# Cross-attention layer on one core: another timetable for the side work, and the side bank released after ScalarE's first pass

## The chip, the core and the metric

The kernel runs on one core of a Trainium2 chip. The metric is the device time of one execution in microseconds, as the median of several runs. The profile is of one such execution, with its own time beside it. The cores' engines are named PE (TensorE; PEld its weight loads), DVE (VectorE), ACT (ScalarE), POOL (GpSimd) and SP (SyncE, here the queue that issues DMAs).

## What is computed

For 16 batches, with x of 512 rows and a context of 1601 rows, both 256 wide, 16 heads of 16 and a feed-forward width of 1024, all in float32:

```python
qn = _layer_norm(Q, ln_q_g, ln_q_b)
q = (qn @ Wq + bq)    # 16 heads
k = (KV @ Wk + bk)
v = (KV @ Wv + bv)
scores = jnp.einsum('bhqd,bhkd->bhqk', q, k) / jnp.sqrt(jnp.float32(DH))
attn = jax.nn.softmax(scores, axis=-1)
ctx = jnp.einsum('bhqk,bhkd->bhqd', attn, v)
x = Q + (ctx @ Wo + bo)
h = _layer_norm(x, ln_ff_g, ln_ff_b)
ff = jax.nn.silu(h @ W1 + b1) @ W2 + b2
return x + ff
```

## The kernel before, in words

**Quarters, tiles, units.** Each batch is worked off in four quarters of four heads. A quarter has 13 tiles of 128 keys (the last has 65), and a tile has two units: in an even unit the scores of the first two heads are made, in an odd one those of the other two. Per unit PE makes two score products (`make_scores`, L1177, three bf16 parts of q and k stacked to 99 rows) into half of the four banks `scores`, and ACT takes their Exp (L817, 1024 wide) into `probs`. In the odd unit PE multiplies the tile before with v (`multiply_v`, L1196, four float32 products that run side by side) into `o_ps`.

**The ring of row products.** Before a quarter's Exp the maxima over all keys must be known, so PE makes the same products the other way round, queries in partitions (`make_rows`, L1162), and DVE takes a maximum over each (`read_rows`, L970). They go through the two banks of `rows_ps` in turn: `make_rows` waits for `rows_read` of the product two before. There are 52 in a quarter, four to a tile, made one quarter ahead, or two quarters from unit 20 on; every thirteenth consists of four products of 65 columns. At unit 19 DVE negates the maxima and splits them (`negate_maxima`), and at unit 22 PE turns them (`turn`, L1102), ACT copies them and SP places them beside q.

**Side work.** Everything else that PE does goes through one bank, `side`, in steps. A step is a group of products with one read of the bank behind it. For the next batch: `ctx` (transposes of the context, L1099), `k` (chunks 0 to 3 of 512, the last of 65, L1108), `x` (transposes of the normalised x), `q`, and `v` (L1116), the last three kinds and k per half s of the heads. For the batch before: `wo` (output projection, L1120, per half hf of the queries), `h` (transposes), `w1` (L1127, four steps per half), `w2` (L1130). ACT reads the bank after the Exp of the step's last unit (`side_step`): one copy for ctx, turn and v, one pass for x, two for h; for k and q two passes, the value itself to `whole` and its first bf16 part to `k_parts`; for w1 four, a half and a tanh for each of two blocks. After the last pass the semaphore `side_read` goes up, and the first product of the next step waits for it. DVE reads the bank for wo and w2 (`add_step`, L875), after the unit's row products, and after wo it takes the moments in three stages over three units (`sum_moments`); POOL then normalises (L600 to L605). POOL also splits k and q into three parts (`read_parts`), waiting for `side_read`, and scales the attention's output to `attT`, which wo needs.

**Who sets the order.** It is written by hand: `PREPARE` and `FINISH` list for each quarter the steps as (first unit, last unit, kind, argument), `PREPARED` the batch and half which they are for. `products_at` spreads the products of a step evenly over its units. `plan` then lays the row products between: it sums the costs of a tile's work by `COST` and puts one row product at every quarter of the sum. All engines walk the same lists, so a step's place holds for each.

```python
while placed < per_tile and done * per_tile >= (placed + MAX_PHASE) * sum(costs):
    tile[u].append(("max", slot))
```

SP fills the stacks of the next quarters in one queue: `fill_stacks(b + 1, 0)` in quarter 2 with 48 copies out of `k_parts` and `q_parts` and `repeat`, `fill_stacks(b, 1)` in quarter 0. The k step of chunk 0 waits on ACT until `k_parts` is free (`placed`).

Of the kernel before, what the change touches and what calls it, by code (L numbers as in the profile page):

```python
# [30 lines left out]
ACT = mybir.ActivationFunctionType  # L31
# [3 lines left out]
P = 128  # L35
# [36 lines left out]
def tiles_in(c):  # L72
# [4 lines left out]

PREPARE = (
    [(0, 1, "v", 0), (2, 3, "v", 1), (4, 5, "v", 2), (11, 11, "v", 3)],
    [(u, u, "ctx", (n // KC, n % KC)) for n, u in enumerate((0, 1, 2, 3, 5, 6, 7, 8))]  # L80
    + [(12, 13, "k", 0), (14, 15, "k", 1), (16, 17, "k", 2), (18, 18, "k", 3), (19, 19, "x", 0), (20, 20, "x", 1),
       (24, 24, "q", 0)],
    [(0, 1, "v", 0), (2, 3, "v", 1), (4, 5, "v", 2), (6, 6, "v", 3)],
    [(0, 1, "k", 0), (2, 3, "k", 1), (4, 5, "k", 2), (6, 6, "k", 3), (8, 9, "q", 0)],
)
PREPARED = ((0, 1), (1, 0), (1, 0), (1, 1))
FINISH = (
    [(8, 9, "wo", 0), (18, 18, "h", 0), (20, 21, "wo", 1), (24, 24, "w1", (0, 0))],
    [(10, 10, "w1", (0, 1))],
    [(8, 8, "w1", (0, 2)), (10, 10, "w1", (0, 3)), (13, 15, "w2", 0), (17, 17, "h", 1), (18, 19, "w1", (1, 0)),  # L90
     (20, 21, "w1", (1, 1))],
    [(11, 12, "w1", (1, 2)), (14, 15, "w1", (1, 3)), (18, 20, "w2", 1)],
)
TURN = [(22, 22, "turn", 0)]


def in_order(*lists):
# [21 lines left out]
        + [("w1", (1, m)) for m in range(4)] + [("w2", 0), ("w2", 1)])  # L119
# [19 lines left out]
def products(kind, arg):  # L139
# [4 lines left out]
    first, second = {"turn": (QT, 1), "x": (QT, 1), "k": (1, KC), "q": (1, KC), "wo": (2, 2), "h": (KC, 2), "w1": (2, KC), "w2": (2, FM)}[kind]  # L144
# [106 lines left out]
def xattn_kernel(nc, x, ctx, wq, bq, wk, bk, wv, bv, wo, bo, w1, b1, w2, b2, gq, cq, gf, cf, out):  # L251
    with ExitStack() as stack:
# [64 lines left out]
        late_sums = [scores[:, 0:CHUNK], scores[:, CHUNK:CHUNK * 2], rows_ps[:, 0, :], rows_ps[:, 1, :]]  # L317
# [40 lines left out]
        late_added = sem("late_added")  # L358
        split = sem("split")
# [63 lines left out]
        def _(sp):  # L423
# [109 lines left out]
            def quarter(b, q, start, steps):  # L533
# [760 lines left out]
```

## Time and profile before

| | |
|---|---|
| median of 3 runs | 3674.42 us (3673.87 to 3680.16) |
| the profiled execution | 3673.56 us |
| its span, first to last instruction | 3671.7 us |
| mean granted clock of TensorE | 0.990 of full speed |
| busy: PE | 3496.4 us (95%), 19620 instructions |
| busy: DVE, ACT, POOL | 2486.6 (68%), 2243.8 (61%), 930.2 us (25%) |
| chain that ended last | PE 79%, DVE 12%, ACT 3% |

Busy time is the union of an engine's instructions. Matmuls are pipelined and the end of each is modelled, so two that stand 0.22 us apart are each shown with 0.38 us. A wait shorter than this overlap is not seen as idle time; the distance between two starts shows it. "Idle before <-releaser" in a row is the idle time ahead of an instruction and what ended it.

### The profile page before, as it was taken

What the parts mean: (1) busy time and instruction counts of PE and PEld (TensorE: products, weight loads), DVE (VectorE), ACT (ScalarE), POOL (GpSimd) and SP (SyncE); (2) the same over time, 40 slices, a digit from 0 to 9 for tenths busy, and PEclk for the clock granted to TensorE, in tenths of its full rate; (3) what the DMA queues carried; (4) which work ended last, traced back from release to release, by engine and by line L of the source; (5) the groups of instructions that cost most, each with busy time, mean ns of one, the idle gap of its engine ahead of it and who ended that gap; (6) DMA issues with size and microseconds to landing.
All of it is one profiled execution on the core that took longest, in us unless ns stands there. A gap on an engine that the chain in (4) does not pass through costs nothing.

```text
span 3671.7 us, 52477 instructions
## 1 busy us (share of the span) xinstructions
PE 3496.4 (95%) x19620; PEld 1553.7 (42%) x19620; DVE 2486.6 (68%) x4582; ACT 2243.8 (61%) x2979; POOL 930.2 (25%) x1338
## 2 busy tenths in 40 slices
PE   5899999999999999999999999999999999999997
PEld 2333443444444344443444434444444444434435
DVE  6767667676676766767676676766767676676761
ACT  1466666656666665666656666566666656666564
POOL 2122223222231322314222231222313223132202
PEclk7999999999999999999999999999999999999999
DMA  4222212232121322212232122321213222122200
GB/s 97 60 40 56 36 30 51 41 66 40 34 44 33 66 42 42 50 29 54 42 65 36 27 51 38 66 40 35 47 33 63 42 42 50 30 53 42 42 7 12
DMA packets 121535, 162.96 MB, mean 44 GB/s; under 512 B 37040, under 2 KB 102592, under 8 KB 118208
## 3 DMA queue, kind: packets, MB, share of 16 engines
q1 hardware_dynamic: 120896, 159.40, 22.2%
q8 instruction: 155, 2.54, 0.3%
q14 instruction: 100, 0.82, 0.1%
q10 hardware_dynamic: 384, 0.20, 0.0%
HBM read 46.43 MB, written 8.39 MB: 15 GB/s over the span
## 4 chain that ended last, share of the span: by engine, by line
PE 79%; DVE 12%; ACT 3%; issue 2%; SPq 2%; DMA 1%; POOL 0%; DVEq 0%
PE o_ps L1196 20%; PE rows_ps L1162 19%; PE scores L1177 14%; DVE chunk_max L970 8%; PE side L1130 6%; PE side L1127 6%; PE side L1116 5%; PE side L1108 5%; ACT probs L817 2%; PE side L1112 1%; PE side L1120 1%; DVE stats L848 1%; DVE resid L875 1%; SPq L417 1%; PE side L1099 1%
## 5 line engine op out<-in xcount | busy, mean ns | idle before, releaser
L970 DVE TENSOR_REDUCE chunk_max<-rows_ps 128x1 f32<-128x512 f32 (+1 forms) x3328 | 2117.3, 666 | 1046.1 <-PE rows_ps L1162 1037.8
L817 ACT ACTIVATE probs<-scores 128x1024 f32<-128x1024 f32 (+1 forms) x1664 | 1676.9, 1024 | 1136.6 <-PE scores L1177 1129.5
L1162 PE MATMUL rows_ps<-k_stack,q_stack 96*128 96x512 bf16 (+1 forms) x4096 | 1216.0, 338 | 79.5 <-DVE chunk_max L970 52.3
L1177 PE MATMUL scores<-q_stack,k_stack 99*128 99x512 bf16 (+1 forms) x3328 | 1037.2, 380 | 7.6 <-DMA q_stack<-shift_parts 4.7
L1196 PE MATMUL o_ps<-probs,v_sb 128*32 128x512 f32 x6656 | 886.4, 605 | 0.4 <-ACT probs L817 0.4
L1162 PEld LDWEIGHTS rows_ps<-k_stack,q_stack 96*128 96x128 bf16 x4096 | 332.3, 97 | 1164.5 <-DVE chunk_max L970 959.5
L1177 PEld LDWEIGHTS scores<-q_stack,k_stack 99*128 99x128 bf16 (+1 forms) x3328 | 324.9, 100 | 304.3 <-issue 42.3
L585 POOL TENSOR_TENSOR rest<-whole,k_parts 128x512 f32<-128x512 f32 x124 | 117.1, 944 | 994.4 <-ACT k_parts L762 990.0
L1127 PE MATMUL side<-hT,w_sb 128*128 128x256 f32 x968 | 259.0, 380 | 0.0
L1196 PEld LDWEIGHTS o_ps<-probs,v_sb 128*32 128x32 f32 x6656 | 130.8, 108 | 294.4 <-issue 220.4
L1130 PE MATMUL side<-w_sb,ffT 128*128 128x256 f32 x960 | 244.9, 381 | 0.6
L1116 PEld LDWEIGHTS side<-wv_sb,ctxT 128*128 128x128 f32 x1612 | 221.3, 188 | 41.9 <-ACT v_sb L748 8.5
L1116 PE MATMUL side<-wv_sb,ctxT 128*128 128x128 f32 x1612 | 236.5, 278 | 1.1
L641 POOL TENSOR_TENSOR o_sb<-o_sb,denom 128x512 f32<-128x512 f32 x32 | 40.6, 1269 | 717.7 <-DVE denom L956 717.7
L1108 PE MATMUL side<-ctxT,wk_sb 128*128 128x512 f32 x496 | 214.4, 513 | 0.3 <-ACT k_parts L762 0.3
L1127 PEld LDWEIGHTS side<-hT,w_sb 128*128 128x128 f32 x968 | 183.4, 191 | 47.5 <-ACT tanh_sb L710 4.7
L1130 PEld LDWEIGHTS side<-w_sb,ffT 128*128 128x128 f32 x960 | 179.5, 189 | 49.1 <-issue 7.6
L709 ACT ACTIVATE ffT<-side,half_b 128x256 f32<-128x256 f32 x242 | 115.1, 476 | 88.4 <-PE side L1127 85.7
L600 POOL TENSOR_TENSOR newton<-rstd 128x2 f32<-128x2 f32 (+1 forms) x144 | 28.4, 197 | 500.1 <-DVE half_var L863 492.6
L586 POOL TENSOR_TENSOR k_parts<-whole,k_parts 128x512 bf16<-128x512 f32 x124 | 117.6, 948 | 0.0
L710 ACT ACTIVATE tanh_sb<-side,half_b 128x256 f32<-128x256 f32 x242 | 115.3, 476 | 0.0
L588 POOL TENSOR_TENSOR k_parts<-rest,k_parts 128x512 bf16<-128x512 f32 x124 | 111.1, 896 | 9.7
(126 smaller groups left out, 2045.6 us busy)
## 6 DMA issues: line engine op xcount, KB each, us to landing
k_stack<-k_parts SPq DMA_DIRECT2D x768, 50.0 KB, 2.2
k_stack<-k_stack SPq DMA_DIRECT2D x192, 200.1 KB, 5.6
ctx_nat<-in_ctx SPq DMA_DIRECT2D x47, 512.0 KB, 4.0
q_stack<-q_stack SPq DMA_DIRECT2D x192, 64.0 KB, 3.4
q_stack<-q_parts SPq DMA_DIRECT2D x756, 16.0 KB, 1.8
x_nat<-in_x SPq DMA_DIRECT2D x16, 512.0 KB, 6.0
resid<-in_x SPq DMA_DIRECT2D x32, 256.0 KB, 2.8
out<-resid SPq DMA_DIRECT2D x32, 256.0 KB, 2.5
```

The costliest lines, as they stand in the source:

```text
L585: seq.inc(nc.gpsimd.tensor_tensor(rest[:, 0:w], src, first, ALU.subtract))
L586: seq.inc(nc.gpsimd.tensor_tensor(second, src, first, ALU.subtract))
L710: last = nc.scalar.activation(tanh[:, cols], src[:, cols], ACT.Tanh, bias=half_b1[:, m:m + 1], scale=0.5)
L817: nc.scalar.activation(probs[0:rows, (q + t) % 2, 2 * LQ * pair:2 * LQ * (pair + 1)], scores[0:rows, 2 * LQ * pair:2 * LQ * (pair + 1)], A ...
L970: nc.vector.tensor_reduce(dst, src, AX.X, ALU.max).then_inc(rows_read, 1)
L1108: ins = nc.tensor.matmul(side[:, 0:width(arg)], wk_sb[:, j, P * s:P * (s + 1)], ctxT[:, j, CHUNK * arg:CHUNK * arg + width(arg)], start=(j ...
L1116: ins = nc.tensor.matmul(side[0:rows, P * t:P * (t + 1)], ctxT[:, j, P * i:P * i + rows], wv_sb[:, j, P * s:P * (s + 1)], start=(j == 0), ...
L1127: ins = nc.tensor.matmul(side[:, QH * i:QH * (i + 1)], w1_sb[:, j, P * m:P * (m + 1)], hT_of[hf][:, j, :], start=(j == 0), stop=(j == KC - 1))
L1130: ins = nc.tensor.matmul(side[:, D * i:D * (i + 1)], ffT_of[hf][:, j, P * i:P * (i + 1)], w2_sb[:, j, :], start=(j == 0), stop=(j == FM - 1))
L1162: last = nc.tensor.matmul(rows_ps[:, m % 2, d0:d0 + w], q_stack[s][0:STACK, h, P * t:P * (t + 1)], k_stack[s][0:STACK, h, k0:k0 + w], star ...
L1177: ins = nc.tensor.matmul(scores[0:keys_in(t), LQ * j:LQ * (j + 1)], k_stack[s][:, h, P * t:P * t + keys_in(t)], q_stack[s][:, h, :], start ...
L1196: last = nc.tensor.matmul(o_ps[32 * j:32 * j + 32, :], v_sb[q // 2][0:rows, t, col:col + 32], probs[0:rows, (q + t) % 2, LQ * j:LQ * (j + 1)],
```

## The change

It has three parts.

1. **The timetable.** `PREPARE` and `FINISH` have new units and in part new quarters. v of the second half is made in quarter 0 of its own batch, v of the first half in quarter 2 of the batch before; k of the second half begins in quarter 2; three w1 steps of the first half stand in quarter 0, one in quarter 1. Side work by `COST` was 27136, 29960, 47616 and 41992 in the four quarters and is 35328, 38152, 39424 and 33800; most steps of v take three units and w1 two. `PREPARED` goes, and `half_of` and `batch_of` tell for each step what it is for.
2. **w2 in two steps per half**, one for each 128 queries, each with its own sum of 256 on DVE. At the end of the kernel two more banks serve for this.
3. **The release.** For k and q `side_read` goes up after the pass to `whole`; the first part is made from `whole`, with a semaphore `first_parts` of its own for POOL. For w1 it goes up after the two halves; one tanh over 512 follows from `ffT`, with `tanh_made` for DVE. ACT waits for its own first passes before the second.

```diff
-    [(0, 1, "v", 0), (2, 3, "v", 1), (4, 5, "v", 2), (11, 11, "v", 3)],
+    [(0, 2, "v", (1, 0)), (3, 5, "v", (1, 1)), (9, 11, "v", (1, 2)), (12, 12, "v", (1, 3))],
...
-    [(8, 9, "wo", 0), (18, 18, "h", 0), (20, 21, "wo", 1), (24, 24, "w1", (0, 0))],
+    [(6, 8, "wo", 0), (15, 15, "h", 0), (16, 17, "wo", 1), (18, 19, "w1", (0, 0)), (20, 21, "w1", (0, 1)),
+     (23, 24, "w1", (0, 2))],
...
-    first, second = {"turn": (QT, 1), "x": (QT, 1), "k": (1, KC), "q": (1, KC), "wo": (2, 2), "h": (KC, 2), "w1": (2, KC), "w2": (2, FM)}[kind]
+    first, second = {"turn": (QT, 1), "x": (QT, 1), "k": (1, KC), "q": (1, KC), "wo": (2, 2), "h": (KC, 2), "w1": (2, KC), "w2": (1, FM)}[kind]
...
-                pool.wait_ge(side_read, step_value(start, k))
+                pool.wait_ge(first_parts, b * 10 + n + 1)
...
                     wait(act, split, b * 10 + (n - 1))
-                    nc.scalar.activation(whole[:, n % 2, 0:w], src[:, 0:w], ACT.Identity, bias=bias, scale=scale)
-                    last = nc.scalar.activation(parts[:, 0, off:off + w], src[:, 0:w], ACT.Identity, bias=bias,
-                                                scale=scale)
+                    nc.scalar.activation(whole[:, n % 2, 0:w], src[:, 0:w], ACT.Identity, bias=bias, scale=scale)\
+                        .then_inc(side_read, 1)
+
+                    act.wait_ge(side_read, step_value(start, k))
+                    nc.scalar.copy(parts[:, 0, off:off + w], whole[:, n % 2, 0:w]).then_inc(first_parts, 1)
+                    return
                 else:
                     hf, m2 = arg
+                    for half in range(2):
+                        m = 2 * m2 + half
+                        last = nc.scalar.activation(ffT[:, m, :], src[:, QH * half:QH * (half + 1)], ACT.Identity,
+                                                    bias=half_b1[:, m:m + 1], scale=0.5)
+                    last.then_inc(side_read, 1)
+
+                    act.wait_ge(side_read, step_value(start, k))
                     if m2 > 0:
 
                         act.wait_ge(silu_done, b * 8 + (4 * hf + m2))
-                    last = halves_step(src, kind, arg, ffT, tanh_sb, hT)
+                    nc.scalar.activation(tanh_sb[:, :], ffT[:, 2 * m2:2 * m2 + 2, :].rearrange("p m q -> p (m q)"),
+                                         ACT.Tanh).then_inc(tanh_made, 1)
+                    return
...
-                dve.wait_ge(side_read, step_value(start, k))
+                dve.wait_ge(tanh_made, b * 8 + (4 * hf + m2 + 1))
```

**The order of instructions on PE, quarter 0, tiles 7 and 8.** In these rows `scores`, `rows_ps`, `o_ps` and `side` name the bank that is written. Before:

```order
L1196 MATMUL o_ps<-probs,v_sb 32x512 x4
L1162 MATMUL rows_ps<-k_stack,q_stack 128x512 x2
L1177 MATMUL scores<-q_stack,k_stack 128x512
L1162 MATMUL rows_ps<-k_stack,q_stack 128x512
L1177 MATMUL scores<-q_stack,k_stack 128x512 x2
L1162 MATMUL rows_ps<-k_stack,q_stack 128x512
L1177 MATMUL scores<-q_stack,k_stack 128x512
L1196 MATMUL o_ps<-probs,v_sb 32x512 x4
L1162 MATMUL rows_ps<-k_stack,q_stack 128x512 x2
L1177 MATMUL scores<-q_stack,k_stack 128x512 x2
L1162 MATMUL rows_ps<-k_stack,q_stack 128x512
```

Now, from the products with v of tile 6 on:

```order
L1232 MATMUL o_ps<-probs,v_sb 32x512 x4
L1198 MATMUL rows_ps<-k_stack,q_stack 128x65 x4
L1198 MATMUL rows_ps<-k_stack,q_stack 128x512
L1213 MATMUL scores<-q_stack,k_stack 128x512 x2
L1198 MATMUL rows_ps<-k_stack,q_stack 128x512
L1213 MATMUL scores<-q_stack,k_stack 128x512 x2
L1198 MATMUL rows_ps<-k_stack,q_stack 128x512
L1158 MATMUL side<-ident,h_nat 128x128 x4
L1232 MATMUL o_ps<-probs,v_sb 32x512 x4
L1198 MATMUL rows_ps<-k_stack,q_stack 128x512 x2
L1213 MATMUL scores<-q_stack,k_stack 128x512 x2
```

Before, two row products stand behind the products with v, and one score between them and the third; now two scores stand there. Such a pair behind the products with v is found 19 times in a batch before and seven times now.

**PE, quarter 0, behind the step wo 1.** Before, the turn came next on the side bank:

```order
L1120 MATMUL side<-wo_sb,attT 128x256
L1196 MATMUL o_ps<-probs,v_sb 32x512 x4
L1162 MATMUL rows_ps<-k_stack,q_stack 128x512
L1177 MATMUL scores<-q_stack,k_stack 128x512 x2
L1162 MATMUL rows_ps<-k_stack,q_stack 128x512
L1102 MATMUL side<-ident_bf,neg_parts 12x128 x4
L1177 MATMUL scores<-q_stack,k_stack 128x512
```

Now w1 does, one row product after the one behind the products with v:

```order
L1155 MATMUL side<-wo_sb,attT 128x256
L1232 MATMUL o_ps<-probs,v_sb 32x512 x4
L1198 MATMUL rows_ps<-k_stack,q_stack 128x512
L1213 MATMUL scores<-q_stack,k_stack 128x512 x2
L1198 MATMUL rows_ps<-k_stack,q_stack 128x512
L1162 MATMUL side<-hT,w_sb 128x256 x2
L1198 MATMUL rows_ps<-k_stack,q_stack 128x512
```

The distance in row and score products from the end of wo 1 to the next step is the same; the step that waits for the sum is another.

**ACT, a w1 step** (`side_ready` is the end of the step's products). Before, in quarter 1:

```order
L817 ACTIVATE probs<-scores 128x1024 [waits scores_ready]
L817 ACTIVATE probs<-scores 128x1024 [waits pv_done,scores_ready]
L709 ACTIVATE ffT<-side,half_b 128x256 [waits silu_done,side_ready]
L710 ACTIVATE tanh_sb<-side,half_b 128x256
L709 ACTIVATE ffT<-side,half_b 128x256
L710 ACTIVATE tanh_sb<-side,half_b 128x256
L817 ACTIVATE probs<-scores 128x1024 [waits scores_ready]
```

Now, in quarter 0, with the turn behind it:

```order
L844 ACTIVATE probs<-scores 128x1024 [waits pv_done,scores_ready]
L844 ACTIVATE probs<-scores 128x1024 [waits scores_ready]
L787 ACTIVATE ffT<-side,half_b 128x256 [waits side_ready]
L787 ACTIVATE ffT<-side,half_b 128x256
L795 ACTIVATE tanh_sb<-ffT 128x512 [waits silu_done,side_read]
L844 ACTIVATE probs<-scores 128x1024 [waits pv_done,scores_ready]
L752 CAST shift_parts<-side 12x512 [waits side_ready]
L844 ACTIVATE probs<-scores 128x1024 [waits scores_ready]
```

The four passes over `side` became two, and the third reads `ffT`, behind a wait of ACT for its own passes.

## Rows read from the trace of the kernel before

**Rows 1.** Windows, quarters 0 to 3 of batch 5: busy us (instructions) by engine, clock

```profile
1201.80:1255.10 53.30, 50.62 (x309) 22.65 (x310) 39.05 (x80) 31.14 (x38) 15.52 (x33) 1.00 0.44 82
...
1255.10:1308.50 53.40, 51.74 (x292) 20.31 (x288) 38.36 (x76) 38.03 (x53) 22.65 (x32) 1.00 0.07 21
...
1308.50:1368.00 59.50, 58.59 (x343) 29.80 (x340) 38.24 (x68) 35.84 (x50) 4.91 (x5) 1.00 0.36 64
...
1368.00:1424.20 56.20, 55.53 (x292) 23.98 (x292) 37.75 (x67) 35.27 (x47) 15.66 (x16) 1.00 0.04 12
```

**Rows 2.** Waits of PE: us in total, times, longest

```profile
PE rows_ps L1162 <- DVE chunk_max L970: 52.3, 160, 0.9
```

**Rows 3.** Timeline of PE, k steps of quarter 1: start, us, line, operation

```profile
1281.93 1.06 PE L1196 MATMUL o_ps<-probs,v_sb 128*32 128x512 f32 x8
...
1282.93 0.39 PE L1162 MATMUL rows_ps<-k_stack,q_stack 96*128 96x512 bf16 x1
...
1283.81 1.02 PE L1108 MATMUL side<-ctxT,wk_sb 128*128 128x512 f32 x2
...
1284.67 0.38 PE L1162 MATMUL rows_ps<-k_stack,q_stack 96*128 96x512 bf16 x1
```

**Rows 4.** Timeline of PE and DVE around unit 8 of quarter 0

```profile
1217.77 0.61 PE L1162 MATMUL rows_ps<-k_stack,q_stack 96*128 96x512 bf16 x2
...
1218.20 1.29 DVE L970 TENSOR_REDUCE chunk_max<-rows_ps 128x1 f32<-128x512 f32 x2 [0.99 <-PE rows_ps L1162]
...
1218.95 0.39 PE L1162 MATMUL rows_ps<-k_stack,q_stack 96*128 96x512 bf16 x1
```

**Rows 5.** Timeline of PE, tile 12 of quarter 2

```profile
1363.59 0.61 PE L1162 MATMUL rows_ps<-k_stack,q_stack 96*128 96x512 bf16 x2
...
1364.76 0.39 PE L1162 MATMUL rows_ps<-k_stack,q_stack 96*128 96x512 bf16 x1 [0.35 <-DVE chunk_max L970]
```

**Rows 6.** Timeline of PE, unit 12 of quarter 0

```profile
1227.82 0.39 PE L1162 MATMUL rows_ps<-k_stack,q_stack 96*128 96x512 bf16 x1 [0.47 <-DVE chunk_max L970]
```

**Rows 7.** Timeline of PE, units 0 and 1 of quarter 1

```profile
1254.51 0.60 PE L1177 MATMUL scores<-q_stack,k_stack 99*128 99x512 bf16 x2
...
1255.06 0.63 PE L1099 MATMUL side<-ident,ctx_nat 128*128 128x128 f32 x4
...
1256.69 0.55 PE L1099 MATMUL side<-ident,ctx_nat 128*128 128x128 f32 x3 [0.35 <-ACT ctxT L734]
```

**Rows 8.** Timeline of PE, units 21 and 22 of quarter 0

```profile
1245.33 0.39 PE L1162 MATMUL rows_ps<-k_stack,q_stack 96*128 96x512 bf16 x1
...
1247.10 0.39 PE L1102 MATMUL side<-ident_bf,neg_parts 128*12 128x128 bf16 x4 [0.73 <-DVE resid L875]
```

**Rows 9.** Groups of DVE by form: busy us, mean ns of one

```profile
L875 DVE TENSOR_TENSOR resid<-side,resid 128x512 f32<-128x512 f32 x60 | 40.8, 680 | 10.0 <-PE side L1130 10.0
...
L1005 DVE TENSOR_TENSOR bo_row<-o_ps,bo_row 128x256 f32<-128x256 f32 x1 | 0.4, 425 | 2.2 <-PE o_ps L1216 2.2
```

**Rows 10.** Groups of ACT by form: the first passes over the side bank

```profile
L748 ACT COPY v_sb<-side 128x512 f32<-128x512 f32 x93 | 54.6, 587 | 40.8 <-PE o_ps L1196 35.0 <-PE side L1116 0.4
...
L738 ACT ACTIVATE qnT<-side,cq_c,gq_c 128x512 f32<-128x512 f32 x30 | 23.6, 786 | 0.0
...
L761 ACT ACTIVATE whole<-side,bk_c 128x65 f32<-128x65 f32 x31 | 9.6, 311 | 1.4 <-PE side L1108 1.4
...
L709 ACT ACTIVATE ffT<-side,half_b 128x256 f32<-128x256 f32 x242 | 115.1, 476 | 88.4 <-PE side L1127 85.7
```

**Rows 11.** Timeline of POOL, DVE and SP's queue: what h, wo and k wait for

```profile
1212.21 1.27 POOL L642 TENSOR_TENSOR attT<-attT,o_sb 128x512 f32<-128x512 f32 x1
...
1223.90 0.68 DVE L875 TENSOR_TENSOR resid<-side,resid 128x512 f32<-128x512 f32 x1
...
1230.72 2.44 POOL L605 TENSOR_SCALAR h_nat<-resid,moments,rstd 128x256 f32<-128x256 f32 x2
...
1337.74 7.54 SPq L417 DMA_DIRECT2D q_stack<-q_parts  x12
```

More of the change, by code:

```diff
@@ L151, in products_at @@
     for n, (first, last, kind, arg) in enumerate(steps):
-        todo, units = products(kind, arg), last - first + 1
+        todo, units = products(kind, half_of(kind, arg)[1]), last - first + 1
         for k, product in enumerate(todo):
@@ L643, in scale_group, with splits @@
                         .then_inc(att_ready, 1)
-            def splits(b, s, start, steps):
-                for k, (_, _, kind, arg) in enumerate(steps):
+            def splits(b, steps):
+                for _, _, kind, arg in steps:
                     if kind in ("k", "q"):
-                        read_parts(b, s, start, k, arg if kind == "k" else NCH)
+                        s, c = half_of(kind, arg)
+                        read_parts(b, s, c if kind == "k" else NCH)
             def prologue():
@@ L668, in quarter @@
                 kinds = [step[2:] for step in steps]
-                ahead, s = PREPARED[q]
                 if q == 3:
-                    splits(b + ahead, s, start, steps)
+                    splits(b + 1, steps)
                 if q > 0:
@@ L684, in quarter @@
                 if q != 3:
-                    splits(b + ahead, s, start, steps)
+                    splits(b + 1, steps)
             def epilogue(start):
@@ L863, in take_moments, with add_sum, add_step @@
                     nc.vector.tensor_scalar(v, v, -0.5, None, ALU.mult).then_inc(guessed, 1)
-            def add_step(b, start, k, kind, hf):
+            def add_sum(kind, arg, sums):
+                if kind == "wo":
+                    dst, sums = resid[arg][:, :, :], sums[:, :].rearrange("p (t d) -> p t d", d=D)
+                else:
+                    dst, sums = resid[arg[0]][:, arg[1], :], sums[:, 0:D]
+                return nc.vector.tensor_tensor(dst, sums, dst, ALU.add)
+            def add_step(b, start, k, kind, arg):
+                hf = arg if kind == "wo" else arg[0]
                 dve.wait_ge(side_ready, step_value(start, k))
@@ L1046, in epilogue @@
                         late_silu(*arg)
-                for hf in range(2):
-                    late_sum("w2", hf)
+                for kind, arg in LATE_DVE[2:]:
+                    late_sum(kind, arg)
             walk(dve, prologue, quarter, epilogue, [(seq, DVE_SEQ_PER_BATCH)])
@@ L1060, in side_product @@
                 side = late_bank((kind, arg)) if late else side_bank if opening is None else opening_bank(opening)
-                hf = 0 if not late else arg[0] if kind == "w1" else arg
+                hf = 0 if not late else arg[0] if kind in ("w1", "w2") else arg
                 if n == 0:
```

82 lines of the change are left out of this document (38 added, 44 removed), and 8 rows, old and new, of tables (FINISH, PREPARE).

## The prediction

> **What bounds the kernel now.** I read the windows of one middle batch first, then the waits, then the timeline of TensorE, VectorE and ScalarE inside a few tiles. In the windows [rows 1] TensorE is busy 50.62 of 53.30, 51.74 of 53.40, 58.59 of 59.50 and 55.53 of 56.20 us, at a granted clock of 1.00, while VectorE has 38 to 39 and ScalarE 31 to 38 us: TensorE's order of work sets the time, and all fourteen full batches take 222.3 to 222.7 us (worked out from the start of each quarter's first Exp). The waits view [rows 2] puts only 52.3 us down to the row maxima, but it understates: a matmul's modelled end covers the first 0.17 us of each wait. So I use distances from start to start.
>
> With nothing late, a score or row product takes 0.22 us, a w1/w2/wo product 0.43, a v product or two transposes 0.22, a k or q product 0.86 (1283.81 to 1284.67), the four products with v 1.00 plus 0.09 of changing over [rows 3]. The work is the same in both kernels (46 or 48 steps, equal products), so only what a start is late beyond these distances can change. In the batch from 1201.8 I count these excesses start by start:
>
> - **The ring of row products**: two banks, so the third product waits until the maximum over the first is read: 1217.77 to 1218.95, 1.18 us, of which 0.43 passes before VectorE starts, and the two reads take 1.29 [rows 4]. After the pair of row products behind the products with v, two scores do not fill it: 0.30 us each time, ten times a batch. One score fills less: 1363.59 to 1364.76, 0.51 us [rows 5], four times at about that. Sum 5.0.
> - **The same ring, VectorE held up** by moments, negation or sums in tiles with little side work, the largest 0.63 us [rows 6]. Fourteen such excesses, sum 3.1.
> - **The one side bank**, when a step's successor comes before it is read. ctx (0,1) starts 2.18 us after the first score of the unit in which ctx (0,0) ended [rows 7], though the products between fill only 1.7: ScalarE does the unit's Exp first, then the copy. The turn in quarter 0 waits for VectorE's sum of wo 1: last row product 1245.33, turn 1247.10, 1.77 us where 0.97 is filled, so 0.80 lost [rows 8]. Seven such places, sum 2.7 (ctx 1.3, k 3 to x 0.14, wo to v 0.24, wo to turn 0.80, w2 to h 0.23). A late Exp and a late silu add 0.5.
>
> **The change, part by part.** *Balance.* Side work by quarter goes from 27, 30, 48, 42 to 35, 38, 39, 34 thousand columns (the planner's own units). No work disappears; what changes is how many tiles have a pair of row products without side work between. In the order of the changed kernel I find four places of the 0.30 kind, one of 0.51 (quarter 3, tile 11) and one (quarter 2, tile 9) that I put at 0.37. That is 2.1 instead of 5.0: **-2.9 us a batch**.
>
> *VectorE's extra work.* The moments of wo 0 and of x now lie beside v or w1 products: nearly nothing is left of 1.9 us there. The negation at unit 19 of quarter 1 has q after it with long gaps but only two scores before the third row product: 0.6. With 0.3 in quarter 0, 0.15 in quarter 3 and small ones I get 1.5 instead of 3.1: **-1.6**. The w2 sum is split: two sums of 256 at 425 ns instead of one of 512 at 680 [rows 9], 0.17 us more twice a batch, in VectorE's idle time. The page Perfetto Trace Analysis of the Trainium skill, section Optimizing Scalar/DVE Operations, speaks against such splits with a fixed cost of about 125 ns for a VectorE operation on PSUM: by it 0.25 us a batch instead of my 0.34; the rows decide, and both vanish beside the path.
>
> *The side bank.* This is the price. In the new order I count twenty places where a step follows its predecessor with no products with v between, or behind a VectorE sum. Release of the bank, from the unit's first score: 2.18 us where ScalarE makes one copy (0.587), 2.38 for x (0.786), 1.91 for the last k (0.311), 2.45 for two passes of 0.476, of which the second adds 0.37 by overlap [rows 7, 10]. Filled until the successor, by the distances above:
>  - ctx to ctx, now four pairs: 0.5, 0.44, 0.54, 0.4 = 1.9.
>  - k 3 to x stays, 0.14.
>  - New behind ScalarE: v to v 0.44, v to h 0.50, v to w1 0.43, turn (priced like the copy) to w1 0.44, to k 0.44, to w2 0.66, x to q 0.63, k 3 to w1 0.27, w1 to q 0.28 = 4.1.
>  - Behind VectorE, where the sum waits for the read of the row product just before: wo 0 to v 0.5, wo 1 to w1 0.9 (as [rows 8], no longer in front of the turn), w2 to w2 0.75, w2 to v 0.7, w2 to turn 0.6, w2 to w2 in quarter 3 0.26 = 3.7. The shorter sum, 0.26 us, is already off these.
>
> Sum 9.8 instead of 2.7, and the late Exp and silu gone: **+6.6**. The first-pass release is inside these: without it k and w1 would cost 0.2 to 0.75 more at the places where they have a near successor (k 3 to x, k 3 to w1, w1 to q); the other k, q and w1 steps have the products with v behind them and were covered before too, as the k tile shows [rows 3]. Unknown is the second pass: ScalarE now waits for its own first pass, and the tanh runs over 512 from SBUF. Nearest rows: 0.476 each for halves; I take 0.7 for the whole, less than the two it replaces, and nothing on the path, since VectorE's silu comes a unit later. From below it could save 0.2 us a step of ScalarE, from above cost as much; ScalarE has 15 us idle in every quarter.
>
> *Other queues.* The wo step starts 2 units earlier: attT is done 11.7 us after the quarter's start now (1212.21 plus 1.27) [rows 11]; the tiles before unit 6 fill 13. h starts 3 units earlier: from the start of the sum of wo (1223.90) to the end of h_nat (1230.72 plus 2.44) is 9.3 us now [rows 11], 11.0 with the reads of row maxima that fall between VectorE's steps, and 11.2 are filled. Both covered, by 1.3 and by 0.2 us. k (1,0) moves into quarter 2, unit 21, and ScalarE waits there for the 24 and more DMAs that empty k_parts: SP issues the last at 1345.3, landed 1.2 later, 38 us into the quarter, the step comes at 48. SP's queue keeps its order; the stores of y come early or 2 us later and nobody waits for them.
>
> **Sum.** -2.9 -1.6 +6.6 = +2.1 us a batch: 29 us over the fourteen full ones. Batch 15 has this quarter 0 and a loose rest, +2. Batch 0 has no finishing work, so its many light tiles profit from v over three units: about six ring waits of 0.5, -3. Prologue and epilogue -0.5 (one sum of 256 shorter at the end). The profiled execution took 3673.56 (span 3671.7 and 1.9 around), 0.9 below the median 3674.42: 3673.6 + 27.5 is 3701, against the median 3702. I forecast **3700**.
>
> **Rivals.** *ScalarE's release is early enough.* For it: in light units the Exp could start sooner than I assume, and 2.18 is measured at ctx alone. If the nine new places behind ScalarE cost 0.5 together instead of 4.1, the batch gains 1.5: 3673.6 - 22 - 1, 3650. It decides from a release at 1.75 us, before the successor's turn. Against it: both ctx pairs show 2.18. The same page and section of the Trainium skill says that breaking up instructions may let work complete sooner where ScalarE or VectorE cause bubbles without being saturated; by that rule this rival would be right, and the trace bears it out at w1 and k only. 0.20.
> *The two balance out* (also: the timetable moves waits and removes none). If the new places cost about two thirds of my price, 14 times 2.1 is gone: 3674. 0.13.
> *A chain is late too*: h_nat or attT come after their step, since my cover is 0.2 and 1.3 us; each batch would pay 1 to 2.5 us more, 3728. 0.10.
> The forecast itself has 0.57; its own range, with the places behind the bank 1.5 us dearer or cheaper a batch, is 3679 to 3722. The range for 8 in 10 is 3650 to 3735. No change means within 0.2% or 7 us, about what a measurement can tell: faster 0.21, same 0.14, slower 0.65.
>
> **What would show it.** Quarters nearer to each other: I expect about 55.5, 57.5, 57 and 54.5 us. TensorE's waits for chunk_max well below 52.3 us, its waits for side behind ctxT, v_sb, shift_parts and resid several times as many. Wrong would be: w1 behind wo 1 starting less than 1.5 us after the last row product; a v or ctx successor less than 2 us after the unit's first score; quarter 1 shorter than 55 us; or a wait for attT or h_nat in the middle batches.

## The result: slower by 1.0%, and where the time went

The changed kernel takes 3713.76 us (median of 4, 3712.43 to 3715.43), beside it the kernel before 3674.14 (median of 4, 3673.59 to 3680.16): ratio 1.010, 95% interval 1.0088 to 1.0112. The forecast was 3700, slower; the sign holds, the size is 14 us short. The page of the changed kernel, its span, busy times and the chain that ended last:

```profile
span 3713.6 us, 52452 instructions
...
PE 3500.3 (94%) x19620; PEld 1561.2 (42%) x19620; DVE 2541.3 (68%) x4614; ACT 2248.0 (61%) x2859; POOL 934.9 (25%) x1338
...
PE 81%; DVE 8%; ACT 7%; issue 4%; DMA 0%; SPq 0%; POOL 0%; DVEq 0%
```

No engine's share of the span has changed by more than one point; TensorE is still the chain. The windows of quarters 0 to 3 of batch 5 (us, busy time with the number of instructions for PE, PEld, DVE, ACT, POOL, then granted clock, DMA share, GB/s) answer to [rows 1]:

```profile
1217.40:1272.90 55.50, 53.70 (x326) 25.94 (x327) 42.59 (x82) 34.13 (x44) 17.58 (x34) 1.00 0.42 79
1272.90:1330.70 57.80, 54.99 (x303) 23.16 (x301) 38.58 (x75) 38.40 (x52) 23.37 (x32) 1.00 0.08 21
1330.70:1388.00 57.30, 55.04 (x322) 26.23 (x322) 38.24 (x67) 35.20 (x45) 7.13 (x7) 1.00 0.37 64
1388.00:1442.60 54.60, 52.87 (x283) 21.78 (x280) 37.65 (x67) 32.74 (x41) 11.05 (x12) 1.00 0.05 12
```

The quarters are nearer to each other, 55.5, 57.8, 57.3, 54.6 instead of 53.3, 53.4, 59.5, 56.2, at the same clock. Every one has 1.7 to 2.8 us in which TensorE is idle; before, quarter 2 had 0.9 and quarter 3 0.7. The waits view names what it is idle for (us in total, times, longest):

```profile
PE rows_ps L1198 <- DVE chunk_max L1002: 33.5, 96, 0.6
...
PE side L1134 <- ACT ctxT L750: 18.0, 58, 0.4
PE side L1162 <- DVE resid L896: 10.9, 15, 0.7
PE side L1151 <- DVE resid L896: 10.8, 29, 0.5
```

The ring's waits fell from 52.3 us, 160 times [rows 2] to 33.5, 96 times. Each of the waits for `side` comes once, twice or four times in every batch; the view has eleven more lines of this kind (w2 behind VectorE's sum 8.4, w2 behind the turn 7.4, q behind x 7.1, the turn behind the sum 6.5, w2 behind a silu 5.1, h behind v 5.1, and so on). The change trades waits in the ring for waits at the one bank `side`.

By the first Exp of each quarter all fourteen full batches take 225.2 us instead of 222.3 to 222.7, 2.85 more on average. Together that is 39.9 us; batch 0 has 3.9 more, batch 15 has 1.5 less, and the two ends together 0.4 less: 41.9, as the spans differ. This is the profiled execution, with 3715.43 us the longest of the four.

### The profile page after: what moved, and what is told of

Its sections match the earlier page's. It is cut to its first block, busy times and chain, and to the rows that moved or that the text cites. A ratio compares the mean times of both kernels' runs of the same rounds, so it can differ in the third digit from the quotient of the medians.

```text
span 3713.6 us, 52452 instructions
## 1 busy us (share of the span) xinstructions
PE 3500.3 (94%) x19620; PEld 1561.2 (42%) x19620; DVE 2541.3 (68%) x4614; ACT 2248.0 (61%) x2859; POOL 934.9 (25%) x1338
## 4 chain that ended last, share of the span: by engine, by line
PE 81%; DVE 8%; ACT 7%; issue 4%; DMA 0%; SPq 0%; POOL 0%; DVEq 0%
PE o_ps L1232 22%; PE rows_ps L1198 18%; PE scores L1213 14%; PE side L1166 6%; PE side L1162 6%; PE side L1151 5%; PE side L1143 5%; DVE chunk_max L1002 4%; ACT probs L844 4%; PE side L1147 1%; PE side L1155 1%; DVE resid L896 1%; PE side L1134 1%; ACT ctxT L750 1%; ACT v_sb L764 1%
## 5 line engine op out<-in xcount | busy, mean ns | idle before, releaser
L1002 DVE TENSOR_REDUCE chunk_max<-rows_ps 128x1 f32<-128x512 f32 (+1 forms) x3328 | 2153.4, 667 | 1037.8 <-PE rows_ps L1198 1027.3
L1198 PE MATMUL rows_ps<-k_stack,q_stack 96*128 96x512 bf16 (+1 forms) x4096 | 1235.8, 338 | 44.8 <-DVE chunk_max L1002 33.5
L1198 PEld LDWEIGHTS rows_ps<-k_stack,q_stack 96*128 96x128 bf16 x4096 | 346.2, 97 | 1065.2 <-DVE chunk_max L1002 858.4
L1162 PE MATMUL side<-hT,w_sb 128*128 128x256 f32 x968 | 271.7, 385 | 20.4 <-DVE resid L896 10.9
L1166 PE MATMUL side<-w_sb,ffT 128*128 128x256 f32 x960 | 269.9, 386 | 21.3 <-DVE resid L896 8.4
L1151 PEld LDWEIGHTS side<-wv_sb,ctxT 128*128 128x128 f32 x1612 | 229.3, 188 | 75.1 <-DVE resid L896 25.2
L1151 PE MATMUL side<-wv_sb,ctxT 128*128 128x128 f32 x1612 | 246.3, 279 | 14.9 <-DVE resid L896 10.8
L616 POOL TENSOR_TENSOR newton<-rstd 128x2 f32<-128x2 f32 (+1 forms) x144 | 33.5, 233 | 433.8 <-DVE half_var L888 426.2
L655 POOL TENSOR_TENSOR attT<-o_sb,denom 128x512 f32<-128x512 f32 x32 | 41.3, 1290 | 313.7 <-DVE denom L988 313.7
L1143 PEld LDWEIGHTS side<-ctxT,wk_sb 128*128 128x128 f32 x496 | 91.7, 191 | 35.9 <-ACT shift_parts L752 11.6
```

Of the source, the lines that this page charges most:

```text
L1002: nc.vector.tensor_reduce(dst, src, AX.X, ALU.max).then_inc(rows_read, 1)
L1143: ins = nc.tensor.matmul(side[:, 0:width(arg)], wk_sb[:, j, P * s:P * (s + 1)], ctxT[:, j, CHUNK * arg:CHUNK * arg + width(arg)], start=(j ...
L1151: ins = nc.tensor.matmul(side[0:rows, P * t:P * (t + 1)], ctxT[:, j, P * i:P * i + rows], wv_sb[:, j, P * s:P * (s + 1)], start=(j == 0), ...
L1162: ins = nc.tensor.matmul(side[:, QH * i:QH * (i + 1)], w1_sb[:, j, P * m:P * (m + 1)], hT_of[hf][:, j, :], start=(j == 0), stop=(j == KC - 1))
L1166: ins = nc.tensor.matmul(side[:, 0:D], ffT_of[hf][:, j, P * t:P * (t + 1)], w2_sb[:, j, :], start=(j == 0), stop=(j == FM - 1))
L1198: last = nc.tensor.matmul(rows_ps[:, m % 2, d0:d0 + w], q_stack[s][0:STACK, h, P * t:P * (t + 1)], k_stack[s][0:STACK, h, k0:k0 + w], star ...
```

## The experiments

Twelve kernels ran. "A batch" is the mean of the fourteen full batches of the profiled execution, by the start of the first Exp of its quarters. In most kernels all but one or two of the fourteen agree within 0.1 us. Two have two lengths each: `table_old_release` has twelve of 226.88 and two of 227.16, `after_turn_free` six of 224.01 and eight of 224.42; batch 5, in which distances are read, is one of the 227.16 and one of the 224.01. Ratios are to the kernel before on the same chip: 3674.14 us for the changed kernel, and 3677.5, 3677.2 and 3677.8 us in the three sessions of the others.

| kernel | timetable | release | a batch | ratio (interval) |
|---|---|---|---|---|
| before | old | last pass | 222.37 | 1 |
| release_only | old | first pass | 222.20 | 0.9987 (0.9977 to 0.9996) |
| old_table_split | old, w2 split | first pass | 222.13 | 0.9987 (0.9978 to 0.9997) |
| table_old_release | new | last pass | 226.92 | 1.0176 (1.016 to 1.0191) |
| changed | new | first pass | 225.22 | 1.010 (1.0088 to 1.0112) |
| slow_copy_before | old | last pass, copies doubled | 225.51 | 1.0137 (1.0122 to 1.0152) |
| slow_copy_after | new | first pass, copies doubled | 229.17 | 1.0276 (1.0259 to 1.0293) |
| after_turn_free | new, 3 steps later | first pass | 224.24 | 1.0057 (1.0042 to 1.0072) |
| after_dve_free | new, 4 steps later | first pass | 223.67 | 1.0042 (1.0025 to 1.0059) |
| after_silu_later | new, w2(1,0) later | first pass | 226.05 | 1.0133 (1.0118 to 1.0148) |
| after_all_free | new, 16 steps moved or shortened | first pass | 220.07 | 0.9888 (0.9873 to 0.9902) |
| spread | old quarters, spread | last pass | 219.88 | 0.9899 (0.9884 to 0.9914) |
| spread_release | old quarters, spread | first pass | 219.71 | 0.9878 (0.9864 to 0.9893) |
| spread2_release | the same, 4 steps moved | first pass | 221.41 | 0.995 (0.9935 to 0.9965) |

**The change taken apart.** Three kernels separate the timetable, the release and the split of w2. `release_only` is the kernel before with this, and the same for w1; `old_table_split` has in addition `w2` in two steps in the places of the one; `table_old_release` is the changed kernel without it.

```diff
 nc.scalar.activation(whole[:, n % 2, 0:w], src[:, 0:w], ACT.Identity, bias=bias, scale=scale)
+    .then_inc(side_read, 1)
-nc.scalar.activation(parts[:, 0, off:off + w], src[:, 0:w], ACT.Identity, ...)
+act.wait_ge(side_read, step_value(start, k))
+nc.scalar.copy(parts[:, 0, off:off + w], whole[:, n % 2, 0:w]).then_inc(first_parts, 1)
```

> The old timetable and unsplit w2, with only the release behind ScalarE's first pass. If the lost time is the quick successors on the side bank, this has none of the new ones: k 3 to x loses up to 0.14 us less and a late Exp 0.3 less per batch, so 3664 to 3672 us. If ScalarE's wait for its own first pass and the tanh from SBUF are what costs (rival), each of 18 steps a batch pays and the time is over 3685.

> The old timetable, each w2 step cut in two in its old place (units 13-14 and 15, 18 and 19-20), with the new release. By the side bank: two new successors behind a VectorE sum of 256, some 0.3 us each, against 0.3 to 0.5 saved by the release: 3666 to 3676 us. By the rival that the split sums load VectorE: 3690 or more.

> The new timetable and split w2, with the bank released behind the last pass as before (two for k and q, four for w1). By the side bank: k 3 to x and k 3 to w1 0.2 us dearer each, w1 to q 0.7, all other k, q and w1 steps have the products with v behind them: 1.1 to 1.4 us a batch more than the changed kernel, 3728 to 3736 us. By the rival that the release costs: below 3700.

In the old timetable the release alone gives 0.2 us a batch, less than the 0.44 expected: x behind k 3 no longer waits 0.14, but the late Exp is still 0.26 us late, where it was 0.33. The split gives nothing there. With the new timetable the same release is worth 1.7 us a batch, more than the 1.1 to 1.4 expected. The trace of `table_old_release` shows the largest piece in its waits, q behind a w1 step:

```profile
PE side L1141 <- ACT tanh_sb L726: 14.1, 14, 1.0
```

That is 1.0 us, once a batch; in the changed kernel the same place has 3.9 us in 14 times, 0.3 each. By distances q behind w1 waits 1.17 us instead of 0.44, and w1 behind k 3 0.49 instead of 0.27. Three places wait that do not in the changed kernel: w1 behind q 0.25, x behind k 3 0.14, v behind w1 0.12. The first and the last of the three were not in the forecast of this run. So the release does what it says, exactly where a successor is near, and the old timetable has hardly such a place. The timetable with its split costs 4.5 us a batch with the old release and 3.1 with the new one: the loss is that of the two together. The split is not free in the new places: 0.72 and 0.19 us are waited between the two steps of one w2, a successor that only the split makes. No run has the new timetable without it, so how the loss divides between them stays open.

**Is ScalarE's copy on the path?** In both kernels the copies of ctx and v were preceded by one of the same size into a scratch tile, so that the bank comes free a copy later.

```diff
+nc.scalar.copy(scratch[:, kc, 0:width(c)], src[:, 0:width(c)]).then_inc(scratched, 1)
+act.wait_ge(scratched, tally[0])
 last = nc.scalar.copy(ctxT[:, kc, CHUNK * c:CHUNK * c + width(c)], src[:, 0:width(c)])
```

> The kernel before, with a second copy of the side bank (to a scratch tile, result unused) ahead of the real one in every ctx and v step, so that the bank is released about 0.65 us later there. By the side bank only quick successors pay: ctx (0,0), (1,0), (2,1) in each batch, 0.5 to 0.65 us each, so 1.6 to 2 us a batch and 23 to 30 us in all: 3697 to 3705. By the rival that ScalarE's load as such matters, all 16 steps pay.

> The same second copy in the changed kernel. By the side bank seven quick successors pay it (ctx four times, of which the short one little; v to v, v to h, v to w1): 3.5 to 4.5 us a batch, 50 to 65 us in all over 3713. If the new places were covered, the addition would be as in the kernel before, 25 to 30 us.

The changed kernel pays 3.95 us a batch, as expected. The kernel before pays 3.1, which is more than the 1.6 to 2 expected. Its waits:

```profile
PE side L1107 <- ACT ctxT L739: 39.0, 45, 1.0
...
PE side L1124 <- ACT v_sb L756: 12.4, 30, 0.7
```

The ctx pairs were on the path already. The second line is new: v(1) behind v(0) at the start of quarters 0 and 2, which the products with v had covered with less than one copy to spare. "Covered" has a margin, and mine was not read. The rival that ScalarE releases early enough falls, but not by the total, since a place that is covered can pay too. It falls by the single places. In the changed kernel v to v, v to h, v to w1 and three ctx pairs grow by 0.62 us each, from 0.44, 0.53, 0.44 and 0.44 to 0.54 us, and the fourth ctx pair by 0.25: that is the whole 3.95. The covered v to v of the kernel before grew from nothing to 0.57.

**Freeing the new near successors.** `after_turn_free` begins the three steps behind the turn in unit 24 instead of 23; `after_dve_free` begins the four steps behind a VectorE sum one unit later.

```diff
-     (23, 24, "w1", (0, 2))],  [... (23, 25, "w2", (0, 0))],  [... (23, 24, "k", (1, 1))]
+     (24, 24, "w1", (0, 2))],  [... (24, 25, "w2", (0, 0))],  [... (24, 25, "k", (1, 1))]
```

```diff
-(9, 11, "v", (1, 2))   (18, 19, "w1", (0, 0))   (0, 3, "w2", (0, 1))   (4, 6, "v", (0, 0))
+(10, 11, "v", (1, 2))  (19, 19, "w1", (0, 0))   (1, 3, "w2", (0, 1))   (5, 6, "v", (0, 0))
```

> The changed kernel with the three steps behind the turn (w1, w2, k at unit 23) begun at unit 24. By the side bank the three waits of 0.44, 0.66 and 0.44 us and their second weight load of 0.1 each go: 1.7 to 2 us a batch, 24 to 28 us in all less than 3713, if no ring wait comes back in their place (one pair of row products more in tile 11 could give 0.3 back in each of three quarters): 3686 to 3700. If the bank's turnaround isn't the cause: 3710 to 3715.

> The changed kernel with the four steps that stand right behind a step emptied by VectorE (the third v part behind wo(0), w1(0,0) behind wo(1), w2(0,1) behind w2(0,0) over the quarter's start, v(0,0) behind w2(0,1)) each begun one unit later. In the changed kernel these four waits cost 0.46, 0.89, 0.72 and 0.62 us in batch 5, and each restart 0.105 more: 3.1 us a batch. Theory A (the loss is what the side bank's successors wait for, and TensorE is the bound): the waits go, the ring takes back about a third, so 1.9 to 2.5 us a batch less, 15 batches, 3676 to 3686 us, ratio 1.001 to 1.004 to the kernel before. Rival (VectorE as a whole is what the quarters wait for, and a freed place in the timetable is paid back in the ring in full): 3708 to 3716 us.

The first gives back 1.0 us a batch: 1.85 go, and the ring takes 0.6 in batch 5 and in the five batches like it, about 1.0 in the other eight. The second gives back 1.55 and not 1.9 to 2.5. Its distances tell why: w1 behind wo 1 still waits 0.46 of 0.89, w2 over the start of the quarter 0.29 of 0.72, v behind w2 0.19 of 0.62. One unit later is not far enough behind VectorE, whose sum comes after the read of a row product. The rival, that the ring pays all of it back, falls in both.

**One wait moved.** In quarter 3 the first product of w2(1,0) waits for the last silu; here it begins two units later.

```diff
-(12, 16, "w2", (1, 0)), (17, 21, "w2", (1, 1))
+(14, 16, "w2", (1, 0)), (17, 21, "w2", (1, 1))
```

> The changed kernel with w2(1,0) of quarter 3 begun in unit 14 instead of unit 12 (its products then stand in 3 units instead of 5). In the changed kernel its first product waits 0.47 us for VectorE's last silu, 15 times. Theory A (a wait that is taken away is given back once): 0.47 + 0.105 us a batch less, of which the ring may take a third: 3705 to 3709 us. Rival (units 12 and 13 lose their cover, as two light tiles): the ring takes 0.5 us or more a batch, 3713 to 3722 us.

Slower by 0.83 us a batch. The wait for the silu is gone, but w2(1,1) now waits longer. In the changed kernel, from its timeline (start, us, line, operation, idle before):

```profile
1422.62 0.60 PE L1166 MATMUL side<-w_sb,ffT 128*128 128x256 f32 x2
1423.06 0.59 PE L1213 MATMUL scores<-q_stack,k_stack 99*128 99x512 bf16 x2
1423.43 0.41 DVE L896 TENSOR_TENSOR resid<-side,resid 128x256 f32<-128x256 f32 x1
...
1423.90 0.70 PE L1166 MATMUL side<-w_sb,ffT 128*128 128x256 f32 x2
```

and the same place in `after_silu_later`:

```profile
1425.12 0.59 PE L1166 MATMUL side<-w_sb,ffT 128*128 128x256 f32 x2
1425.55 0.38 PE L1198 MATMUL rows_ps<-k_stack,q_stack 96*128 96x512 bf16 x1
1425.77 0.59 PE L1213 MATMUL scores<-q_stack,k_stack 99*128 99x512 bf16 x2
1427.05 0.70 PE L1166 MATMUL side<-w_sb,ffT 128*128 128x256 f32 x2 [0.68 <-DVE resid L896]
```

w2(1,0) ends in the same unit, but with more products in it they stand last there, a row product comes behind them, and VectorE reads that before it takes its sum: 1.93 us from the last pair to the next instead of 1.28. In addition tiles 5 and 6 lost their cover: the ring waits 0.52 and 0.54 us there, where it had one of 0.30. The rival's effect is in it, and beside it one that neither theory had.

**Equal quarters without near successors.** `after_all_free` joins the edits of `after_turn_free` and `after_dve_free` and frees v, q, w1 and w2 as well.

```diff
-(0, 2, "v", (1, 0)), (3, 5, "v", (1, 1))   (19, 21, "q", 0)   (10, 11, "w1", (1, 0))   (5, 7, "q", 1)
-(3, 4, "w1", (1, 2)), (8, 10, "w1", (1, 3)), (12, 16, "w2", (1, 0)), (17, 21, "w2", (1, 1))
+(0, 1, "v", (1, 0)), (3, 4, "v", (1, 1))   (20, 21, "q", 0)   (11, 11, "w1", (1, 0))   (6, 7, "q", 1)
+(4, 4, "w1", (1, 2)), (8, 9, "w1", (1, 3)), (12, 15, "w2", (1, 0)), (17, 20, "w2", (1, 1))
```

> The changed kernel with equal quarters kept, but nearly every step begun one unit behind the end of the one before it, those behind the turn two units (the ctx steps stay as they are, and so does the pair v(0,1), h(1)). The waits this removes in batch 5 come to 7.5 us a batch, with 0.105 us at each of 13 restarts 8.9. Theory A: the ring takes a third of it back, as it did when only the three steps behind the turn were freed (1.85 removed, 1.2 gained): 5 to 6 us a batch less, 3625 to 3640 us, ratio 0.987 to 0.991: equal quarters with free successors are about as good as the old quarters with free successors (3641 us without, 3632 us with the earlier release). Rival 1 (VectorE's work spread evenly is not reachable, the ring takes back more than half): 3645 to 3670 us. Rival 2 (equal quarters are worth something of their own): under 3620 us.

It takes 3635.33 us (3634.97 to 3638.76), 5.2 us a batch less than the changed kernel. Its ring:

```profile
PE rows_ps L1198 <- DVE chunk_max L1002: 44.4, 129, 0.6
```

44.4 us instead of 33.5: the ring took part back, as expected, since steps over fewer units leave more row products without side work between them.

**The old quarters, spread.** The timetable of before with its quarters' loads, but with products over more units where no successor is near, and a free unit behind wo, w2 and h. Of the edit, q and four w1 steps, which take one unit more or begin earlier, are left out here.

```diff
-(2, 3, "v", 1), (4, 5, "v", 2), (11, 11, "v", 3)   (8, 9, "wo", 0)   (20, 21, "wo", 1)
+(2, 5, "v", 1), (6, 7, "v", 3), (12, 17, "v", 2)   (8, 10, "wo", 0)  (20, 20, "wo", 1)
-(13, 15, "w2", 0), (17, 17, "h", 1), (18, 19, "w1", (1, 0)), (20, 21, "w1", (1, 1))   (18, 20, "w2", 1)
+(13, 16, "w2", 0), (18, 18, "h", 1), (20, 21, "w1", (1, 0)), (24, 24, "w1", (1, 1))   (16, 20, "w2", 1)
...
```

> The kernel before with another timetable, quarters and release as before: products of v, wo, w1, w2 and q spread over more units, so that light tiles get side work, but no step begins in the second unit of a tile that its predecessor ends in the first, and nothing follows at once behind a VectorE sum. If both mechanisms are right, ring waits fall by about 2 us in quarter 0 and 0.3 in quarter 2 and the turn's 0.8, v's 0.24 and h's 0.23 go: 3 to 3.7 us a batch, 3620 to 3634 us. If balance is what counts, the quarters are as uneven as before and it stays at 3670 to 3675.

> The same timetable with the release behind the first pass. No k, q or w1 step has a quick successor but k 3 to x: 0 to 8 us below the spread timetable alone. If the release is worth something everywhere: more than 15 us.

> The fastest kernel so far (old quarters, products spread, no step close behind another, release behind the first pass: 3632 us) with w2(0) of quarter 2 begun in unit 14 instead of 13, since its first product waits 0.50 us for the silu there, and with v(2) one unit earlier, wo(0) over two units and w1(1,0) one unit earlier. Theory A: 0.5 to 0.6 us a batch less, 3622 to 3628 us. Rival (the ring takes it back): 3631 to 3635 us.

`spread` is 2.5 us a batch faster than before, where 3 to 3.7 were expected: the ring's excesses fall by about 1 us, from 8.1 to 7.1, and not by 2.3. With the release it takes 3632.16 us (3631.17 to 3635.09), 1.2% less than before and 2.2% less than the changed kernel, the fastest of all; `after_all_free` is about 0.1% behind. `spread2_release` was to take its wait for a silu away and lost 1.7 us a batch. I had put h right behind w2 and w1 right behind h: w2 ends in unit 17, h stands in 18, w1 begins in 19. Its timeline there:

```profile
1347.42 0.38 PE L1176 MATMUL rows_ps<-k_stack,q_stack 96*128 96x512 bf16 x1
...
1348.53 0.65 PE L1137 MATMUL side<-ident,h_nat 128*128 128x128 f32 x4 [0.73 <-DVE resid L889]
...
1349.46 0.38 PE L1176 MATMUL rows_ps<-k_stack,q_stack 96*128 96x512 bf16 x1
...
1350.30 0.92 PE L1141 MATMUL side<-hT,w_sb 128*128 128x256 f32 x3 [0.46 <-ACT hT L705]
```

1.11 and 0.84 us where a row product fills 0.22: 0.89 and 0.62 lost, the same prices as in the changed kernel, paid for one silu of 0.5. A third, v(2) in unit 11 behind wo(0) that ends in unit 9, waits 0.24 for VectorE's sum, as long as v(3) waited in the same units of the kernel before. The miss is mine, and it repeats the case's lesson in a kernel of its own.

## The prediction, point by point

**The bound: right.** TensorE's order of work sets the time; what TensorE does is the same, its starts come later.

**The ring: right.** Ten places with two scores behind the pair, four with one, and fourteen where VectorE was held up, 8.1 us a batch, were to become 3.6. The distances of batch 5 give 3.38: four at 0.30, the one of quarter 3 at 0.52 (0.51 forecast), the q place 0.62 (0.6), and tile 10 of quarter 2 with 0.49 where I had put tile 9 at 0.37.

**The near successors: right but for single places.** Twenty were priced at 9.8 us; nineteen wait, and by the same distances they come to about 9.6: ctx 1.9 (1.9), behind ScalarE 4.3 (4.1), behind VectorE 3.4 (3.7). The twentieth is x behind k 3, put at 0.14 as before: the first-pass release took that wait away. q behind w1 costs 0.44 instead of 0.28. Two of them, w1 behind wo 1, and w1 behind the turn (the timeline of the changed kernel, quarter 0):

```profile
1253.31 0.39 PE L1198 MATMUL rows_ps<-k_stack,q_stack 96*128 96x512 bf16 x1
...
1253.97 0.38 PE L1198 MATMUL rows_ps<-k_stack,q_stack 96*128 96x512 bf16 x1
1254.17 1.02 ACT L844 ACTIVATE probs<-scores 128x1024 f32<-128x1024 f32 x1 [1.81 <-PE scores L1213]
1254.34 0.68 DVE L896 TENSOR_TENSOR resid<-side,resid 128x512 f32<-128x512 f32 x1
...
1255.08 1.13 PE L1162 MATMUL side<-hT,w_sb 128*128 128x256 f32 x4 [0.73 <-DVE resid L896]
```

```profile
1264.88 0.60 PE L1213 MATMUL scores<-q_stack,k_stack 99*128 99x512 bf16 x2
...
1265.32 0.38 PE L1198 MATMUL rows_ps<-k_stack,q_stack 96*128 96x512 bf16 x1
1265.37 0.56 ACT L752 CAST shift_parts<-side 12x512 bf16<-12x512 f32 x1
...
1265.98 1.13 PE L1162 MATMUL side<-hT,w_sb 128*128 128x256 f32 x4 [0.27 <-ACT shift_parts L752]
```

1253.97 to 1255.08 is 1.11, less 0.22 for the row product 0.89, forecast 0.9. VectorE begins its sum at 1254.34, only after the maximum before it. 1265.32 to 1265.98 is 0.66, less 0.22 is 0.44, forecast 0.44. The profile calls the second 0.27, since the row product's modelled end lies in the wait.

Two of the signs of being wrong need care in the reading. "Less than 1.5 us after the last row product" is counted as in [rows 8], from the row product ahead of the two scores: from 1253.31 it is 1.77 us. Taken from the last one, at 1253.97, the sign would have shown at 1.11 although the price was right. And a ctx or v successor starts 2.19 us after the unit's first score behind a full copy, but the fourth ctx pair 1.82, since the copy ahead of it is of 65 columns; it was priced as that, at 0.4.

**What was left out, first term: the restart.** Behind such a wait not only the first product is late. The first four products of w1 above take 1255.08 to 1256.05, 0.97 us. Four that follow without a wait take 0.87:

```profile
1256.05 0.38 PE L1198 MATMUL rows_ps<-k_stack,q_stack 96*128 96x512 bf16 x1
...
1259.66 1.03 PE L1162 MATMUL side<-hT,w_sb 128*128 128x256 f32 x4
1260.53 0.38 PE L1198 MATMUL rows_ps<-k_stack,q_stack 96*128 96x512 bf16 x1
```

Thirteen places of batch 5 have this 0.10, about 1.3 us a batch; the kernel before has none over 0.09. Over all second and later products of a step the delays are 1.0 us a batch before and 2.1 now, so 1.1 is new. The sum had the wait for the bank and not the product behind it; ctx has 0.06 at the same point.

**Second: w2(1,0) waits for the last silu**, 0.47 us. I had taken the late silu of before as gone and did not follow the new place. It is not the price of the new tanh pass: `table_old_release`, with the old four passes, waits the same 0.47 there.

```profile
1413.03 0.68 DVE L949 SCALAR_TENSOR_TENSOR ffT<-tanh_sb,ffT 128x512 f32<-128x512 f32 x1
...
1413.16 0.39 PE L1198 MATMUL rows_ps<-k_stack,q_stack 96*128 96x512 bf16 x1
...
1413.85 1.10 PE L1166 MATMUL side<-w_sb,ffT 128*128 128x256 f32 x4 [0.30 <-DVE ffT L949]
```

These two are 1.6 us. Less 0.2 for the ring, 0.2 for the places and some 0.4 that the distances do not resolve, they make 2.1 into 2.85. Over fourteen batches this is about 11 us of the 14 that the forecast lacks.

**Third: batch 0**, -3 forecast, +3.9 measured. About 3 us are TensorE's clock (below), in the profiled execution; the median of the four is 1.7 us below that one, so how much of it is in the median stays open. In `after_dve_free`, where it did not fall, batch 0 took 202.81 us, beside 202.97 before. So the gain of 3 is missing too: quarters 0, 2 and 3 are 1.7 us shorter together, but quarter 1 is 1.5 longer, since ctx to ctx and x to q are as near there as in every batch. I had counted the ring alone. Batch 15 came out 1.5 us shorter, where I had 2 longer; no run was made on it, and why stays open.

**The covers held.** No middle batch waits for attT or h_nat, so the third rival falls. The second pass, taken at 0.7 us, is 629 ns for the tanh and 618 for k and q, and nobody on the path waits for it but the late silu.

**The rivals.** Early enough release: the nine new places behind ScalarE cost 4.3 us and not 0.5, and where v's copy was doubled, at three of the nine, its whole length came on top. A balance of the two: the places cost my full price, and not two thirds. What the runs add is that equal quarters are harmless: without the near successors they are as good as the old quarters, 3635 and 3632 us. What is lost stands at the bank. In `after_all_free` the excesses there fall from 10.1 to 3.8 us a batch, the late second products take 0.9 less, and the ring's excesses rise from 3.4 to 5.4: of 7.2 us that are taken away 5.2 come back as time. In `after_turn_free` it is only 1.0 of 1.85 on average. The Trainium skill, page Perfetto Trace Analysis, section Matmuls, has independent groups rotate through PSUM banks so that one's evacuation overlaps the next one's matmuls. This kernel has one bank for all side work, and no run shows what a second bank would give. The unit that `spread` leaves free behind a step gives the evacuation its room in time instead.

## What to carry to other kernels

Balancing work between phases is worth only what it takes from the waits that sit in the phases; count the successors that come too near to a shared buffer before moving a step, because each costs its evacuation less what lies between, again in every iteration. An earlier release pays where a successor is waiting, here 1.7 us a batch in one timetable and 0.2 in the other. And a step spread over more units fills gaps but moves its own end: leave a free unit behind it, or the next one can pay more than the gap was worth. Behind a sum on VectorE one free unit was too little: 0.46 us stayed in `after_dve_free`, 0.24 in `spread2_release`.

## What the runs showed of the hardware

**The clock in batch 0.** In some of the profiled executions TensorE's granted clock falls for some 7 us in quarter 1 of batch 0. The windows of the changed kernel, and then those of `after_dve_free`, where it stays:

```profile
162.00:165.00 3.00, 1.62 (x12) 0.86 (x11) 1.63 (x3) 1.04 (x2) 0.00 (x0) 1.00 1.07 365
165.00:168.00 3.00, 2.98 (x16) 0.92 (x14) 1.38 (x2) 2.18 (x3) 0.00 (x0) 0.65 0.16 52
168.00:171.00 3.00, 3.00 (x11) 1.26 (x8) 1.05 (x2) 1.37 (x2) 0.00 (x0) 0.50 0.52 173
171.00:174.00 3.00, 3.00 (x19) 1.43 (x17) 2.57 (x6) 2.05 (x4) 0.00 (x0) 0.71 0.00 0
```

```profile
162.00:165.00 3.00, 1.91 (x17) 1.02 (x14) 1.63 (x3) 1.47 (x2) 0.00 (x0) 1.00 1.05 354
165.00:168.00 3.00, 2.98 (x20) 1.04 (x18) 1.38 (x2) 2.36 (x4) 0.00 (x0) 1.00 0.38 116
168.00:171.00 3.00, 2.72 (x19) 1.54 (x21) 2.94 (x6) 2.82 (x5) 0.00 (x0) 1.00 0.49 170
171.00:174.00 3.00, 3.00 (x22) 0.68 (x15) 2.80 (x6) 1.61 (x3) 1.30 (x1) 1.00 0.09 25
```

A clock of 0.50 is the lower of its two levels, 1.2 GHz; the three windows behind lose 3.4 us of full speed by it, and quarter 1 took 57.97 us against 54.94. Ahead of it TensorE waits for the load of `ctx_nat`, here in the changed kernel, and 1.0 us in `after_dve_free`:

```profile
PE side L1134 <- DMA ctx_nat<-in_ctx: 1.3, 1, 1.3
```

All fourteen profiled kernels have a wait of 1.0 to 1.7 us at this place; seven show the fall (the changed one, `release_only`, `old_table_split`, `table_old_release`, `after_silu_later`, `after_all_free`, `spread2_release`) and seven do not. Waits of 1.2, 1.3 and 1.7 us occur on both sides, so its length does not decide it, and what does stays open. Each kernel was profiled once, so the seven need not differ from the others as kernels. The kernel before, whose profiled execution has no fall, took 3672.9 to 3675.0 us in six of nineteen executions, with a mean granted clock of 0.990, and 3676.6 to 3679.1 us in the other thirteen, with 0.989 or 0.988. So a loss of clock of this size comes and goes from one execution of the same kernel to the next; where it fell in those is not recorded. The clock fell in the profiled execution of `release_only` too, so that one's span tells less of the release than its full batches do.

**The restart.** The 0.10 us at the second product was new to me. The trace shows the weight loads of w1 held back with the first product, whose group of four begins at 1255.08, while those of the group at 1259.66 begin 0.22 us ahead of it:

```profile
1255.08 0.73 PEld L1162 LDWEIGHTS side<-hT,w_sb 128*128 128x128 f32 x4 [1.23 <-DVE resid L896]
...
1259.44 0.84 PEld L1162 LDWEIGHTS side<-hT,w_sb 128*128 128x128 f32 x4
```

The Trainium skill, page TensorE: Matmul & The Clock Gate, section Step-by-step: what each phase is for, says that weight loads are pulled ahead of matmuls still in flight. The trace agrees by these two rows: the load at 1259.44 stands under a row product that is still going on, the one at 1255.08 has none, as TensorE had been idle for 0.73 us. That the second load causes the 0.10 was not tested alone.
